# The prologue of a two-layer graph attention kernel, re-dealt between its engines

### Which function is being tuned?

```python
B, N, E, FF, L = (8, 1024, 256, 128, 2)
mask = rel_edges == 0
for k in range(L):
    q = jnp.einsum('bnd,fd->bnf', x, Wq[k]) + bq[k]
    kk = jnp.einsum('bnd,fd->bnf', x, Wk[k]) + bk[k]
    scores = jnp.einsum('bof,bif->boi', q, kk) / SCALE
    scores = jnp.where(mask, -10000000000.0, scores)
    attn = jax.nn.softmax(scores, axis=2)
    attn = jnp.where(mask, 0.0, attn)
    ctx = jnp.einsum('boi,bid->bod', attn, x)
    ctx = jnp.einsum('bnd,ed->bne', ctx, Wc[k])
    x = layer_norm(x + ctx, ln_g[k], ln_b[k])
```

### What does the change do?

The loads of wc and of the second layer's wq and wk move from ScalarE's DMA queue to SyncE's, behind x of graph 0 (wc) and of graph 1 (wq, wk). Of graph 0's chunk peaks, 1 and 3 go to ScalarE. The split of the first q/k weights stands behind the peaks on ScalarE and behind x's scale on VectorE, and its product takes a bank of `scores_ps` of its own. The groups k 0 and k 1 come ahead of q 0, and the first scores wait for q's low half only before their last two matmuls. The first of two runs of warming matmuls (6) is left out. VectorE makes mask 1 before the first step, and mask 3 goes to GpSimd; the order of adj's reloads follows. In the first step ScalarE takes the exp ahead of z's copy.

```diff
-    AHEAD = [("wqk", 0), ("xT", 0), ("xT", 1), ("xT", 2), ("xT", 3), ("q", 0), ("k", 0), ("k", 1), ("wc", 0)]
+    AHEAD = [("wqk", 0), ("xT", 0), ("xT", 1), ("xT", 2), ("xT", 3), ("k", 0), ("k", 1), ("q", 0), ("wc", 0)]
...
-    KEEP_WARM = (6, 12)
+    KEEP_WARM = 12
...
-        EARLY = TILES
-        ODD_MASKS = {0: 1, 2: 3, 4: 5, 5: 7, 6: 13, 7: 15, 8: 9, 10: 11}
-        RELOADS = {0: [0, 1], 1: [2, 4], 2: [6], 3: [3], 5: [5], 6: [7]}
+        POOL_MASKS = [0, 2, 3, 4, 6, 8, 10, 12, 14]
+        DVE_MASKS = {4: 5, 5: 7, 6: 13, 7: 15, 8: 9, 10: 11}
+        DVE_ORDER = [1] + list(DVE_MASKS.values())
+        EARLY = len(POOL_MASKS)
+        RELOADS = {0: [0, 1], 1: [2, 3], 2: [4, 6], 5: [5], 6: [7]}
...
         def bank(n):
+            if n == 0:
+                return scores_ps[:, 0:BANK]
             return (proj_ps + ctx_ps)[n % 4] if n < WIDE else proj_ps[n % 2]
...
             for j in range(TILES // 2):
                 load_x(0, 0, j)
+            for layer in range(L):
+                sp.dma_start(wc_in[:, layer], wc[layer].rearrange("(a p) d -> p a d", p=P)).then_inc(wc_arrived, 16)
             for t in range(2):
                 load_adj(0, t, t)
             for j in range(TILES // 2):
                 load_x(0, 1, j)
-            for t in range(2, ADJ_RING):
-                load_adj(0, t, t)
-            for t in range(ADJ_RING, FIRST_ADJ):
+            for m, w in enumerate((wq, wk)):
+                sp.dma_start(wqk_in[:, 1, m, :], w[1]).then_inc(wqk_arrived[1], 16)
+            for t in range(2, FIRST_ADJ):
                 load_adj(0, t, t)
...
             def step(p, last, g):
-                projections(p, groups_of(last, g))
+                if p > 0 or g > 0:
+                    projections(p, groups_of(last, g))
                 if exists(p, last, g):
...
                                          accum_out=row_sum[:, r:r + 1]).then_inc(probs_made, 1)
+                if p == 0 and g == 0:
+                    projections(p, groups_of(last, g))
...
-            projections(0, AHEAD_GROUPS[:FIRST_Q])
+            for i in range(2):
+                j = 2 * i + 1
+                if i > 0:
+                    act.wait_ge(first_peaks_made, i)
+                act.wait_ge(x_in[0][j], 16)
+                nc.scalar.activation(magnitudes[:, :], nodes[0][:, 2 * j:2 * j + 2, :].rearrange("p a d -> p (a d)"),
+                                     ACT.Abs, accum_out=peaks[:, 0, j:j + 1]).then_inc(first_peaks_made, 1)
+            projections(0, AHEAD_GROUPS[:FIRST_K])
...
-            chunk_peak(1)
-            projections(0, False, AHEAD_GROUPS[:1])
             chunk_peak(2)
...
+            graph_peak(0)
             reach_floor(0)
-            chunk_peak(3)
-            graph_peak(0)
...
-            projections(0, False, AHEAD_GROUPS[1:FIRST_Q])
+            projections(0, False, AHEAD_GROUPS[:FIRST_K])
             dve.wait_ge(wc_arrived, 16 * L)
...
+            make_penalty(nc.vector, dve.wait_ge, 0, DVE_ORDER[0], penalties)
-            projections(0, False, AHEAD_GROUPS[FIRST_Q:FIRST_Q + 1])
+            projections(0, False, AHEAD_GROUPS[FIRST_K:FIRST_K + 1])
...
-                    if t == 0:
+                    if g == 0:
+
+                        pe.wait_ge(proj_split, split_with(last, "k", 0, s))
+                        pe.wait_ge(proj_high, highs_with(p, last, s, AHEAD.index(("q", 0))))
+                    elif t == 0:
...
+                    if g == 0:
+
+                        pe.wait_ge(proj_split, split_with(last, "q", 0, s))
                     for ps, cols in halves:
                         done = nc.tensor.matmul(ps, ql[:, rows], kh[:, cols], start=False, stop=True)
...
-            keep_warm(KEEP_WARM[0])
```

More of the change, by code:

```diff
@@ L71, in gnn_kernel @@
     PEAKS = {4: ("peak", 0, 0), 6: ("peak", 1, 0)}
-    FIRST_Q = AHEAD.index(("q", 0))
+    FIRST_K = AHEAD.index(("k", 0))
     FIRST_GROUPS = len(AHEAD)
@@ L205, in gnn_kernel @@
         later_peaks_made = sem("later_peaks_made")
+        first_peaks_made = sem("first_peaks_made")
         vectors_in = sem("vectors_in")
@@ L302, in peaks_in, with early_mask_made @@
             return [(2 * (p + 1) + i % 2, i // 2)] if 0 <= i < TILES and not last else []
-        EARLY = TILES
-        ODD_MASKS = {0: 1, 2: 3, 4: 5, 5: 7, 6: 13, 7: 15, 8: 9, 10: 11}
-        RELOADS = {0: [0, 1], 1: [2, 4], 2: [6], 3: [3], 5: [5], 6: [7]}
+        POOL_MASKS = [0, 2, 3, 4, 6, 8, 10, 12, 14]
[3 more added lines that the diff above has]
+        RELOADS = {0: [0, 1], 1: [2, 3], 2: [4, 6], 5: [5], 6: [7]}
         def early_mask_with(n):
-            return n // 2 + 1 if n % 2 == 0 else list(ODD_MASKS.values()).index(n) + 1
+            return (POOL_MASKS if n in POOL_MASKS else DVE_ORDER).index(n) + 1
+        def early_mask_made(n):
+            return early_penalties if n in POOL_MASKS else penalties
         def mask_at(n):
@@ L340, in bank @@
         def bank(n):
+            if n == 0:
+                return scores_ps[:, 0:BANK]
             return (proj_ps + ctx_ps)[n % 4] if n < WIDE else proj_ps[n % 2]
         def bank_free(n):
+            if n == 4:
+                return 0
             return n - 3 if n < WIDE else n - 1
@@ L389, in wholes_before @@
         def wholes_before(s, kind, j):
-            order = [("q", 0), ("k", 0), ("k", 1), ("q", 1)]
+            order = [("k", 0), ("k", 1), ("q", 0), ("q", 1)] if s == 0 else [("q", 0), ("k", 0), ("k", 1), ("q", 1)]
             return 4 * s + order.index((kind, j))
@@ L560, in _ @@
                 for n in RELOADS.get(g, []):
-                    sp.wait_ge((early_penalties, penalties)[n % 2], n // 2 + 1)
+                    sp.wait_ge(early_mask_made(n), early_mask_with(n))
                     load_adj(1, n, n)
@@ L611, in _ @@
             scale_products(0, 1, 0)
-            for n in range(0, 2 * TILES, 2):
+            for n in POOL_MASKS:
                 make_penalty(nc.gpsimd, pool.wait_ge, 0, n, early_penalties)
@@ L675, in _ @@
         def _(act):
[L677 to L681, removed]
+            for m, w in enumerate((wq, wk)):
+                act.dma_start(wqk_in[:, 0, m, :], w[0]).then_inc(wqk_arrived[0], 16)
             for m, b in enumerate((bq, bk)):
                 act.dma_start(b_rows[m * L:(m + 1) * L, :], b).then_inc(biases_in, 16)
[L684 to L687, removed]
             act.wait_ge(constants, 2)
@@ L784, in _ @@
             act.wait_ge(biases_turned, 1)
-            nc.scalar.activation(b_sb[:, :, :], scores_ps[:, 0:2 * L].rearrange("p (m l) -> p m l", l=L),
+            nc.scalar.activation(b_sb[:, :, :], scores_ps[:, BANK:BANK + 2 * L].rearrange("p (m l) -> p m l", l=L),
                                  ACT.Identity).then_inc(biases_laid, 1)
-            projections(0, AHEAD_GROUPS[:FIRST_Q])
+            for i in range(2):
[6 more added lines that the diff above has]
+            projections(0, AHEAD_GROUPS[:FIRST_K])
+            act.wait_ge(first_peaks_made, 2)
             for j in range(2):
                 chunk_peak(1, j)
-            projections(0, AHEAD_GROUPS[FIRST_Q:])
+            projections(0, AHEAD_GROUPS[FIRST_K:])
             act.wait_ge(later_peaks_made, 2)
@@ L858, in graph_peak @@
                 if graph == 0:
-                    dve.wait_ge(peaks_made, TILES // 2)
+                    dve.wait_ge(peaks_made, 2)
+                    dve.wait_ge(first_peaks_made, 2)
                 else:
@@ L964, in step @@
                     if s == 0:
-                        dve.wait_ge((early_penalties, penalties)[t % 2], t // 2 + 1)
+                        dve.wait_ge(early_mask_made(t), early_mask_with(t))
                     elif p == 0 and s == 1:
-                        dve.wait_ge((early_penalties, penalties)[t % 2], early_mask_with(TILES + t))
+                        dve.wait_ge(early_mask_made(TILES + t), early_mask_with(TILES + t))
                     elif s % STAGES < 2:
@@ L1026, in step @@
                     nc.vector.bn_stats(stats[:, r, :], y[:, r, :]).then_inc(stats_made, 1)
-                if p == 0 and g in ODD_MASKS:
-                    make_penalty(nc.vector, dve.wait_ge, 0, ODD_MASKS[g], penalties)
+                if p == 0 and g in DVE_MASKS:
+                    make_penalty(nc.vector, dve.wait_ge, 0, DVE_MASKS[g], penalties)
                 for of, n in masks_in(p, last, g):
@@ L1089, in _ @@
             weight_scale(W_DONE[0], [L], None, 0)
-            projections(0, False, AHEAD_GROUPS[FIRST_Q + 1:])
+            projections(0, False, AHEAD_GROUPS[FIRST_K + 1:])
             dve.wait_ge(weight_step, WC_DONE)
@@ L1124, in projection @@
                             pe.wait_ge(xT_landed[c], 16 * (STAGES * p + s - 1))
-                if s == 0 and kind in ("q", "z"):
-                    free = max(free, split_with(last, "wqk" if kind == "q" else "wc", 0, 0))
+                if s == 0 and kind in ("q", "k", "z"):
```

(12 more changed lines are left out.)

### Where does the old version spend its time?

One profiled execution on the slowest core, in us unless ns is written; L12 is line 12 of the kernel. 1 busy time (PEld: TensorE's weight loads), 2 busy tenths in 40 slices (PEclk: granted clock), 3 DMA queues, 4 the chain that ended last, 5 costly groups with the idle time before them and its releaser, 6 DMA issues.

```text
span 698.3 us, 14774 instructions
## 1 busy us (share of the span) xinstructions
PE 686.6 (98%) x5113; PEld 504.1 (72%) x5113; DVE 628.7 (90%) x1298; ACT 511.8 (73%) x836; POOL 488.4 (70%) x808
## 2 busy tenths in 40 slices
PE   8899999999999999999999999999999999999996
PEld 7576767777776777767777776777767777776775
DVE  5999988999898998999999998899989999888897
ACT  4887788677777788777777778877687777777661
POOL 3986766676776666667767667667767667667686
PEclk9999999999999999999999999999999999999999
DMA  9787889889999879889989888998898975566564
GB/s 330 240 209 166 189 215 195 204 168 209 226 197 234 182 172 239 179 176 222 221 202 225 184 186 207 204 190 204 189 224 205 214 181 122 121 144 129 107 151 122
DMA packets 351298, 134.15 MB, mean 192 GB/s; under 512 B 325492, under 2 KB 342904, under 8 KB 351224
## 3 DMA queue, kind: packets, MB, share of 16 engines
q1 hardware_dynamic: 349936, 131.63, 83.7%
q10 hardware_dynamic: 1128, 1.05, 0.5%
q0 software_dynamic: 160, 0.52, 0.2%
HBM read 43.52 MB, written 8.39 MB: 74 GB/s over the span
## 4 chain that ended last, share of the span: by engine, by line
PE 94%; DVE 3%; issue 1%; DMA 1%; ACT 1%; POOL 0%; POOLq 0%; DVEq 0%; ACTq 0%
PE proj_ps L1106 23%; PE ctx_ps L1234 16%; PE ctx_ps L1236 16%; PE ctx_ps L1235 16%; PE scores_ps L1205 8%; PE scores_ps L1203 8%; PE scores_ps L1202 8%; DMA landing<-halves 1%; PE ctx_ps L1106 1%; DVE halves L986 1%; PE scores_ps L1251 0%; DVE masked_scores L977 0%; PE proj_ps L1147 0%; DVE peaks L852 0%; DVE z L847 0%
## 5 line engine op out<-in xcount | busy, mean ns | idle before, releaser
L1234 PE MATMUL ctx_ps<-z,landing 128*128 128x256 f16 x1024 | 279.1, 273 | 1.0 <-DVE y L1013 0.8
L1235 PE MATMUL ctx_ps<-z,landing 128*128 128x256 f16 x1024 | 279.1, 273 | 0.0
L1236 PE MATMUL ctx_ps<-z,landing 128*128 128x256 f16 x1024 | 279.1, 273 | 0.0
L977 DVE CUSTOM_DVE_ANT_0 masked_scores<-scores_ps,penalty 128x1024 f32<-128x1024 f32 x128 | 156.1, 1219 | 29.5 <-PE scores_ps L1205 28.5
L761 ACT ACTIVATE probs_ps<-masked_scores,exp_bias,minus_scale 128x1024 f32<-128x1024 f32 x124 | 149.9, 1209 | 4.1
L986 DVE SCALAR_TENSOR_TENSOR halves<-probs_ps,halves 128x1024 f16<-128x1024 f32 x124 | 151.2, 1219 | 0.0
L634 POOL TENSOR_TENSOR var_eps<-moments,eps 128x1 f32<-128x1 f32 x124 | 28.4, 229 | 150.7 <-DVE moments L1035 150.7
L779 ACT ACTIVATE halves<-probs_ps 128x1024 f16<-128x1024 f32 x124 | 125.7, 1014 | 2.1
L1234 PEld LDWEIGHTS ctx_ps<-z,landing 128*128 128x128 f16 x1024 | 100.2, 98 | 19.8 <-DVE y L1013 1.1
L1235 PEld LDWEIGHTS ctx_ps<-z,landing 128*128 128x128 f16 x1024 | 100.2, 98 | 17.9
L1236 PEld LDWEIGHTS ctx_ps<-z,landing 128*128 128x128 f16 x1024 | 100.2, 98 | 11.7
(11 more groups left out here) (142 smaller groups left out, 1049.3 us busy)
## 6 DMA issues: line engine op xcount, KB each, us to landing
adj_in<-in_adj SPq DMA_DIRECT2D x56, 512.0 KB, 4.6
nodes<-in_x SPq DMA_DIRECT2D x32, 256.0 KB, 3.3
out<-nodes SPq DMA_DIRECT2D x31, 256.0 KB, 2.8
nodes<-in_adj SPq DMA_DIRECT2D x8, 512.0 KB, 7.3
landing<-halves SPq DMA_TRANSPOSE x127, 3.8
xT<-x_halves SPq DMA_TRANSPOSE x56, 3.7
landing<-in_L_gnn_Wc ACTq DMA_DIRECT2D x2, 256.0 KB, 7.9
landing<-in_L_gnn_Wq ACTq DMA_DIRECT2D x2, 128.0 KB, 5.7
```

Source lines behind the costliest of these rows:

```text
L977: nc.vector.tensor_tensor_reduce(out=masked_scores[:, :], in0=scores_ps[:, :], in1=penalty[s % 2][:, t, :], scale=-1.0 / SCALE, scalar=3e3 ...
L1234: nc.tensor.matmul(ps, high, zz[:, i, 0, :], start=i == 0, stop=False)
L1235: nc.tensor.matmul(ps, high, zz[:, i, 1, :], start=False, stop=False)
L1236: done = nc.tensor.matmul(ps, low, zz[:, i, 0, :], start=False, stop=i == TILES - 1)
```

### What were the times without the change?

| | before |
|---|---|
| median of 3 runs | 700.58 us (700.47 to 700.59) |
| profiled execution: its own time | 700.4 us |
| profiled execution: span | 698.3 us |
| TensorE (PE) busy | 686.6 us, 98% |
| VectorE (DVE) busy | 628.7 us, 90% |
| ScalarE (ACT) busy | 511.8 us, 73% |
| GpSimd (POOL) busy | 488.4 us, 70% |
| chain that ended last, share of PE | 94% |

### What happened to the run time?

Change in run time: -0.39%.

The changed kernel takes 698.10 us (median of 6 runs, 696.92 to 698.35) against 700.57 us before (6 runs, 700.47 to 700.74): 2.5 us less by the medians. The ratio of the runs is 0.9961, 95% interval 0.9949 to 0.9973. The profiled execution took 697.29 us with a span of 695.3 us, so this trace is one of the quicker ones and shows 3.0 us. Two executions with a granted clock of 0.66 (1031.75 us, one of six of the version with the masks as before) and 0.56 (1214.14 us, one of the kernel before, run beside the experiments) are left out of all ratios and ranges.

What follows compares the result with a forecast made beforehand. TensorE was taken to have no gap from about 37 us, so only earlier gains count: 1.5 us at the first masked scores plus 1.4 us of TensorE's idle time, 2.9 us, giving 697.7 us, range 696.4 to 699.5.

Steps and rivals of the forecast that it cites:

- What is gained early reaches the end whole: After about 37 us TensorE has no gap worth naming, so earlier gains reach the end whole and later ones count nothing.
- The scale about 1.8 us earlier: Before 12.3 us: two chunk peaks go to waiting ScalarE, the weight half behind the scale; x's scale about 1.8 us earlier.
- The weights' other loads only leave x's way: At the start, before x's scale: moving the weights' other loads only clears x's way; no size was given.
- 1.5 us left at the first masked scores: First masked scores, at 22.05 us before: wc's low half and z's factor ahead of them cut the lead to 1.5 us.
- 1.4 of TensorE's 1.58 idle us won back: From 27 to 37 us: relieving nearly full VectorE of masks and an exp wait wins 1.4 of TensorE's 1.58 idle us.
- GpSimd's extra mask in time: Mask moved from VectorE's list for 27 to 37 us: GpSimd makes it well before its use; no size was given.
- The way to the other side: k, k and q products: without six warming matmuls TensorE stays slow, some 3.9 us more, near 701.6 us; slower given 0.05.

### Why was the prediction right?

**The main cause.** The kernel became 2.5 us faster (698.10 against 700.57 us) because TensorE's unbroken work starts earlier: x's scale came 2.0 us sooner, and the first two steps took 1.06 us less between the scale and the third masked scores. With only two of x's four chunk peaks put back on VectorE the scale came 1.21 us later after VectorE's read of the weights' spread, with only the weights' split put back ahead of it 0.63 us later; with only the masks dealt as before those steps were longer by the whole 1.06 us. These are readings of one trace each; the times of such versions (medians 698.2 to 698.5 us) lie too near to the changed kernel's to confirm them.

**What is gained early reaches the end whole: right.** The fifth step's scores came at 37.64 us instead of 40.73 us, 3.09 us earlier, and the span ended 3.0 us earlier. In eight traces of seven kernels the rest took 657.6 to 657.8 us, as the forecast that TensorE has no gap worth naming from there on had it.

**The scale about 1.8 us earlier: right, a little short.** It came 2.03 us earlier. Two chunk peaks of 0.68 us and the weights' low half left VectorE's row. The prediction took the six warming matmuls that were left out for a risk alone, but the trace makes them part of this gain. In the changed kernel the chain reaches the scale through TensorE's last eight transposes of x and the spread of x's peak right behind them at 9.13 us; in the kernel before, the six warming matmuls stood right ahead of these transposes, from 8.01 to 9.35 us. Left in place they would put the scale some 1.3 us later, an estimate from these times; no run put them back alone.

**"The weights' other loads only leave x's way": not settled.** The prediction gave the move of these loads behind x no price, and indeed nothing in the old kernel waits for x's last chunk. But once ScalarE takes that chunk's peak it wants the chunk near 7.7 us, and with only the loads put back beside x it waited 1.08 us for it and the scale came 1.13 us later after the weights' spread. A wait of 0.94 us was also seen once with the loads behind x, so their share is not settled.

**1.5 us left at the first masked scores: the size was wrong.** Of the scale's lead 1.5 us were to be left at the first masked scores, as wc's low half and z's factor stand ahead of them on VectorE. This step failed: the lead there was 2.25 us, not smaller than at the scale but larger. VectorE waited for TensorE's scores (0.31 us), not for wc's half, and z's factor took 0.15 us instead of the 0.51 us of the trace before. The scale's lead came through whole: q's low half, the last that the scores need now, was ready 2.03 us earlier than k's last low half was before (18.77 against 20.80 us). And with k first, a move that the prediction named without a price, four of the six score matmuls run without q's low half: the scores ended 0.87 us behind the last low half instead of 1.09 us. Whether those 0.22 us reached the end is not shown, as no run put the order back alone; with the masks dealt as before they were gone by the second masked scores.

**1.4 of TensorE's 1.58 idle us won back: too much.** The forecast counted TensorE's idle time between 27 and 37 us as something that a less busy VectorE gives back. Of the 1.58 us, 0.75 us lay between the second and the third masked scores, and there TensorE is now busy 5.97 of 5.97 us. The other 0.83 us lay behind the third masked scores. From there to the fifth step's scores the kernel before and the changed one both take 7.82 us, with TensorE idle 0.83 and 0.74 us, although VectorE's busy time fell from 7.79 to 7.07 us. So the idle time there was not owed to a full VectorE, and the step failed in its size: the lead grew by 0.84 us from the first masked scores to the fifth step's (2.25 to 3.09 us). That the idle time between 27 and 37 us also fell by 0.84 us, to 0.74 us, is chance, as these windows hold later work in the changed kernel. That VectorE saved more than TensorE could use was right: the second masked scores came 3.36 us earlier, and 0.27 us went back in the next step. The two wrong sizes nearly cancel, which is luck: 1.5 + 1.4 = 2.9 us forecast, 2.25 + 0.84 = 3.09 us in the trace.

**GpSimd's extra mask in time: right.** It was done by 23.6 us and first used at 34.20 us. But the move won nothing that a trace shows: VectorE made this mask behind the third masked scores, where the 7.82 us stayed as they were.

**The way to the other side did not come.** The risk named was that without the six extra warming matmuls TensorE keeps the slow pace of its start through k and q. The first pair of the k product took 0.59 us, as the first pair of the q product had before, and the granted clock from 8.4 to 12 us was 1.00 (2.4 GHz).

**The time itself.** The median fell 2.5 us and the profiled execution 3.0 us; a second set of runs of the same kernel gave 697.24 us, 3.2 us below the kernel before on that chip. The forecast of 697.7 us lies between the two medians of the changed kernel.

### What carries over to other kernels?

Where one engine is full for nearly the whole span, only the time at which its unbroken work begins can be won; find that point in the timeline and count only what moves it. A row of small reductions on one engine ahead of a scale can be dealt to an engine that waits for that very scale, but then the next input's landing can become the limit: look at its landing time before counting the gain. Look also at what stands ahead of the next step on the other engines, as the warming matmuls did here. Work that another engine does not wait for belongs in the gap behind the critical step (here a 0.74 us copy into a 0.76 us wait), and a small move can be worth something only once another is made, as the early exp was with the mask gone. Idle time of the full engine is not all to be won: here about half of it stayed where it was when the engine it waited for had less to do.

### What did the hardware show that was not expected?

The start of the kernel is not the same from run to run. Four fp32 transposes took 1.11 us in one trace and 0.60 us in another of the same kernel, both after the same seven warming passes; VectorE's read of the first spread came at 5.46 to 6.08 us over eight traces. The row of the stretch 4.6 to 5.3 us reads a granted clock of 1.00 in both, so only the durations show the difference, and no row shows its cause. Two traces take it apart: with the weights landed at 4.36 us in both (VectorE's first sum starts on it), the changed kernel run again had the fast transposes and the spread at 5.46 us, the version with the weights' split back ahead had slow ones (1.06 us) and 5.99 us. TensorE's pace is 0.53 us of the range of 0.62 us; the first trace of the changed kernel, with a landing at 4.69 us, adds 0.09 us. The Trainium skill, in "TensorE: Matmul & The Clock Gate", section "What you observe", has the change from slow to fast matmuls come up to 500 ns earlier or later from run to run. The 0.53 us here are of a size that this allows, but no run here shows that it is the same thing.

The kernel before spreads less (699.92 to 700.76 us over three sets of runs) than the changed one (696.92 to 698.35 us over two). Its four peaks in one row left a margin of about 2 us for x's last chunk. With the dealt peaks the first trace had some 0.7 us left; in the second ScalarE waited 0.49 us for the chunk, and in the trace with the exp behind z's copy 0.94 us, so that the chunk's 4.7 to 5.9 us to landing can show in the time. That this and the pace of the first transposes make up the spread is argued from the traces and was not tried.
